# Two transformer layers on one core: the second layer's attention rebuilt on strips of TensorE

## The chip, the cores and the metric

One NeuronCore of a Trainium2 chip. The metric is the device time of one execution in microseconds (us); lower is better. TensorE (PE), VectorE (DVE), ScalarE (ACT), GpSimd (POOL) and the DMA queue of SyncE (SP) are programmed by hand with semaphores.

## What is computed

Eight sequences of 512 tokens and width 512 pass through two conditioned transformer layers, all in float32. Layer 0 has one attention head of width 512 and an MLP; layer 1 has 16 heads of width 32. The part that matters:

```python
# layer 1, for each of 8 sequences (B, N, C = 8, 512, 512; H, D = 16, 32)
xn = layer_norm(x) * (1 + scale_msa) + shift_msa
q, k, v = xn @ Wq, xn @ Wk, xn @ Wv            # split into 16 heads
q = q * cos + rotate_half(q) * sin             # the same for k
attn = softmax(einsum('bhnd,bhmd->bhnm', q, k) * D ** -0.5)
x = x + gate_msa * (einsum('bhnm,bhmd->bhnd', attn, v) @ Wo)
x = x + gate_mlp * (gelu(xn2 @ W1) @ W2)
```

rotate_half takes the odd elements of a head, negated, and then the even ones.

## The kernel before, in words

There are four stages, PA (attention 0), PB (MLP 0), PC (attention 1) and PD (MLP 1). Each goes over the eight sequences: the first and the last are written out, the six between are a hardware loop (over_sequences, L251). Between the stages x goes through HBM (x_after_a, b, c).

**Products.** A float32 product is made of three float32r products (L1048 to L1053): each operand is split into a high part (rounded to float32r) and a low part (the rest), and high x high, high x low and low x high are summed in PSUM. XH and XL are the parts of the normalised, transposed x; C_W holds the parts of Wq, Wk, Wv and Wo.

**Stage PC, one sequence** (c_body on each engine):

- Projections: 12 units of 12 products, `project`, four token tiles each for Q, K and V, tokens on partitions. VectorE multiplies Q and K with cos and sin (L731 to L735), GpSimd adds the two (L446).
- For each head, VectorE's `stack` (L743) writes high and low parts side by side as 96 columns (L751, L754), TensorE transposes them (L1284), ScalarE copies them out (L972). A score matmul then contracts over 96 rows (high x high, low x high, high x low together), a single float32r matmul of 128x512 (L1303), 4 per head. VectorE takes the row maximum of each (L762), makes minus the maximum (L769), TensorE transposes it to a row (L1291), and it becomes row 97 of Q for the transposed scores (L1313), 4 per head.
- ScalarE takes exp of the transposed scores (L1008, and rounded to float32r at once in L1007 for tiles 0 and 2; for tiles 1 and 3 VectorE rounds, L804). GpSimd subtracts for the low part (L458), four 128x512 tiles per head. TensorE multiplies both parts with a stack of V's low part, ones and V's high part (96 columns, L1321 and L1322), so that the denominators come in the same PSUM tile. ScalarE copies 64 rows out (L991), VectorE adds them to the others (L777).
- Denominators: each head's row goes to HBM (L336); when four heads are there, they come back compact (L341), VectorE inverts them (L783), they go to HBM and come back broadcast to 32 rows per head (L343, L347). VectorE multiplies (L788), ScalarE makes the high part (L995) and VectorE the low part (L793), and the output product with Wo (`out_product`) follows, then the gate (L870), the residual on GpSimd (L430) and the store.

The order on TensorE is written out by hand: in the turn of head h stand the transposed scores of h, the values of h-1 and the scores of h+2. The order between two sequences is: output products, transposes of the next x (L1101), projections of Q of the next sequence, then the rest. Every engine's queue has its own hand-written order, and an instruction waits for semaphore counts.

In PSUM there are eight banks of 512 columns: two for scores, three for transposed scores, one for values, two for transposes.

The conditioning products of the first layer's setup (`mod_products`, L1066 to L1076) already run as float32 matmuls of 128 rows on four 32-column strips. Each float32 matmul leaves two records in the trace.

## Time and profile before

| | us |
|---|---|
| median of 3 runs | 3264.49 (3261.94 to 3266.05) |
| profiled execution | 3269.22 |
| its span, first to last instruction | 3267.4 |
| TensorE / VectorE / ScalarE / GpSimd busy | 3050.4 / 1706.0 / 1320.0 / 1015.5 |
| mean granted TensorE clock | 0.975 |

The page has the busy time of each engine, the span in slices, the DMA queues, the chain of work that ended last, and groups of instructions by line with their mean duration. Busy times are averages over the four stages. A TensorE matmul's record contains its pipeline latency, so neighbouring records overlap: the distance of starts is what one costs.

### The profile page before, as it was taken

The numbers are of one execution on the slowest core, as the hardware profiler recorded it, in microseconds if no ns is written. First come the engines' busy times: TensorE is split into PE (matmuls) and PEld (weight loads), VectorE is DVE, ScalarE is ACT, GpSimd is POOL, SyncE is SP. The second block draws the span as 40 slices with busy tenths as digits, with TensorE's granted clock in tenths as the row PEclk, the third lists the DMA queues.
The fourth block names the chain that finished last, engine by engine and source line by source line (L and its number), as shares of the span: only waits on it lengthen the run. The fifth ranks groups of instructions, "written<-read, shape, count | busy, mean of one in ns | idle before, by whom it ended". The sixth has DMA issues, their size and how long they took to land.

```text
span 3267.4 us, 43225 instructions
## 1 busy us (share of the span) xinstructions
PE 3050.4 (93%) x14077; PEld 2353.4 (72%) x14077; DVE 1706.0 (52%) x3194; ACT 1320.0 (40%) x2341; POOL 1015.5 (31%) x777
## 2 busy tenths in 40 slices
PE   7999999999999999898989898989897999999998
PEld 5888877888888887565656565756564788888887
DVE  5444444422222225979697979787887522212221
ACT  2323322333223232847483837474656222222221
POOL 0110100110011112758584848475766000000000
PEclk9999999999999999999999999999999999999999
DMA  5321133200111112010101010001010411111100
GB/s 187 120 83 42 67 111 108 82 14 29 42 42 42 42 55 68 8 49 21 37 21 36 24 33 24 33 24 33 24 34 26 146 43 42 42 42 42 42 29 14
DMA packets 130509, 163.51 MB, mean 50 GB/s; under 512 B 40656, under 2 KB 57272, under 8 KB 130376
## 3 DMA queue, kind: packets, MB, share of 16 engines
q1 hardware_dynamic: 130376, 162.05, 14.7%
q8 instruction: 45, 0.74, 0.1%
q14 instruction: 88, 0.72, 0.1%
HBM read 127.88 MB, written 34.14 MB: 50 GB/s over the span
## 4 chain that ended last, share of the span: by engine, by line
PE 59%; issue 18%; POOL 12%; DVE 7%; ACT 2%; DMA 1%; SPq 0%; POOLq 0%; ACTq 0%; DVEq 0%
PE psum L1051 19%; PE psum L1053 18%; PE psum L1052 18%; POOL pe_operands L458 9%; DVE row_max_heads L762 2%; POOL work L446 2%; POOL work L430 1%; PE psum L1101 1%; DVE pe_operands L804 1%; DVE pe_operands L751 1%; DVE pe_operands L680 1%; DVE work L777 1%; PE psum L1075 1%; DMA weight_stage<-in_W 0%; ACT work L889 0%
## 5 line engine op out<-in xcount | busy, mean ns | idle before, releaser
L1051 PE MATMUL psum<-pe_operands 128*128 128x512 f32 x3200 | 1264.6, 395 | 37.9 <-DVE pe_operands L680 11.9
L1052 PE MATMUL psum<-pe_operands 128*128 128x512 f32 x3200 | 1250.8, 391 | 0.0
L1053 PE MATMUL psum<-pe_operands 128*128 128x512 f32 x3200 | 1250.1, 391 | 0.0
L458 POOL TENSOR_TENSOR pe_operands<-work,pe_operands 128x512 fp32r<-128x512 f32 x512 | 686.9, 1367 | 248.8 <-DVE pe_operands L804 129.2
L1051 PEld LDWEIGHTS psum<-pe_operands 128*128 128x128 f32 x3200 | 604.2, 189 | 186.7 <-issue 16.9
L680 DVE TENSOR_TENSOR pe_operands<-work,pe_operands 128x512 fp32r<-128x512 f32 x256 | 187.8, 734 | 1012.1 <-ACT pe_operands L950 1012.1
L1053 PEld LDWEIGHTS psum<-pe_operands 128*128 128x128 f32 x3200 | 603.4, 189 | 128.0
L1052 PEld LDWEIGHTS psum<-pe_operands 128*128 128x128 f32 x3200 | 604.7, 189 | 122.5
L430 POOL TENSOR_TENSOR work<-work 128x512 f32<-128x512 f32 x128 | 167.8, 1335 | 707.8 <-DVE work L707 403.3
L762 DVE TENSOR_REDUCE row_max_heads<-psum 128x1 f32<-128x512 f32 x512 | 336.7, 681 | 17.0 <-PE psum L1303 13.4
L1008 ACT ACTIVATE work<-psum 128x512 f32<-128x512 f32 x512 | 298.9, 616 | 26.8 <-PE psum L1313 25.4
L1303 PE MATMUL psum<-pe_operands 96*128 96x512 f32 x512 | 216.4, 478 | 72.0 <-DVE row_max_heads L762 50.9
L1321 PE MATMUL psum<-pe_operands 128*96 128x512 f32 x512 | 226.8, 443 | 44.3 <-DVE work L777 44.3
L947 ACT ACTIVATE work<-psum 128x512 f32<-128x512 f32 x128 | 76.5, 598 | 472.9 <-PE psum L1053 472.9
L416 POOL TENSOR_TENSOR rstd<-var_eps,minus_half 128x4 f32<-128x4 f32 x32 | 34.9, 1090 | 743.0 <-DVE var_eps L565 743.0
L947 ACT ACTIVATE work<-psum,vectors_T 128x512 f32<-128x512 f32 x128 | 87.8, 686 | 429.9 <-PE psum L1053 429.9
L972 ACT ACTIVATE pe_operands<-psum 96x512 fp32r<-96x512 f32 (+1 forms) x384 | 225.7, 592 | 86.6 <-PE psum L1284 83.2
L1303 PEld LDWEIGHTS psum<-pe_operands 96*128 96x128 f32 x512 | 95.4, 200 | 191.6 <-DVE row_max_heads L762 158.0
L1322 PE MATMUL psum<-pe_operands 128*96 128x512 f32 x512 | 212.9, 416 | 0.0
L1313 PE MATMUL psum<-pe_operands 97*128 97x512 f32 x512 | 205.2, 447 | 4.1 <-DVE pe_operands L797 2.8
L889 ACT ACTIVATE work<-psum,ln_shift,ln_scale 128x512 f32<-128x512 f32 x128 | 93.6, 776 | 207.1 <-PE psum L1101 188.3
L1321 PEld LDWEIGHTS psum<-pe_operands 128*96 128x96 f32 x512 | 87.9, 172 | 108.4 <-DVE work L777 86.3
(95 smaller groups left out, 2744.3 us busy)
## 6 DMA issues: line engine op xcount, KB each, us to landing
work<-in_x SPq DMA_DIRECT2D x16, 1024.0 KB, 6.8
work<-x_after_a SPq DMA_DIRECT2D x16, 1024.0 KB, 6.8
weight_stage<-in_W SPq DMA_DIRECT2D x64, 256.0 KB, 2.9
work<-x_after_b SPq DMA_DIRECT2D x16, 1024.0 KB, 5.7
work<-x_after_c SPq DMA_DIRECT2D x16, 1024.0 KB, 5.7
conditioning_weights<-in_Wc SPq DMA_DIRECT2D x6, 2048.0 KB, 11.9
work<-gates SPq DMA_DIRECT2D x32, 256.0 KB, 6.3
x_after_a<-work SPq DMA_DIRECT2D x8, 1024.0 KB, 4.3
```

What stands on the lines that cost most here:

```text
L458: pool.tensor_tensor(PTL[h % 2][:, t], PE[t], PTH[h % 2][:, t].bitcast(F32), ALU.subtract).then_inc(c_pl, 1)
L680: dve.tensor_tensor(HL[j % 4], HID[j % 4], HH[j % 4].bitcast(F32), ALU.subtract).then_inc(m_lo[phase], 1)
L762: dve.reduce_max(MX1[:, h % 3, s:s + 1], PS[:, e % 2, :], AX.X).then_inc(c_max, 1)
L972: act.activation(dst, PS[0:rows, 6 + T_USE[h, what] % 2, :], ACT.Identity).then_inc(t_evac, 1)
L1008: act.activation(PE[t], PS[:, 2 + e % 3, :], ACT.Exp, scale=SCALE1).then_inc(c_exp, 1)
L1051: pe.matmul(out, xh, wh, start=start, stop=False)
L1052: pe.matmul(out, xh, wl, start=False, stop=False)
L1053: return pe.matmul(out, xl, wh, start=False, stop=stop)
L1303: pe.matmul(PS[:, e % 2, :], QT[h % 3][0:96, P * s:P * s + P], KT[h % 3][0:96], start=True, stop=True).then_inc(c_s, 1)
L1313: pe.matmul(PS[:, 2 + e % 3, :], KT[h % 3][0:97, P * t:P * t + P], QT[h % 3][0:97], start=True, stop=True).then_inc(c_st, 1)
L1321: pe.matmul(PS[0:96, 5, :], v, PTH[h % 2][:, t], start=t == 0, stop=False)
L1322: mm = pe.matmul(PS[0:96, 5, :], v, PTL[h % 2][:, t], start=False, stop=t == TT - 1)
```

## The change

Stage PC is written anew; the other stages keep their code.

- Q and K are projected transposed (dimensions on partitions, four heads of 32 rows per unit of 12 products). The rotation is a product with a transposed cos table, a `stream_shuffle` of the 32 rows of each head, a product with sin on GpSimd and an addition on GpSimd. QK holds float32 values; nothing is split or transposed per head.
- Scores are true float32 matmuls with 32 contraction rows, head h of four on row strip h, each to a bank of its own (`scores`). Transposed scores are the same with exchanged operands, plus a float32r matmul of a ones matrix and the row of minus maxima on the same strip (`scores_t`).
- ScalarE's exp and VectorE's maximum work on pairs of banks (128x1024). Probabilities PT and V stay float32; values are float32 matmuls on four column strips (`attend`). GpSimd sums probabilities over token tiles, a float32 matmul with ones on column strips gives the denominators (`denominators`), with three tiles added up in fewer matmuls.
- Six banks rotate as three pairs through an order RING made at build time; bank 7 takes one unit (of Q, K, V or output O), bank 6 the values.
- The loop has 16 steps per sequence (four groups of four heads, four token tiles each). In step c stand scores of the next group, half a unit, transposed scores of this group, the other half, the values of step c-1. The output product, the gate and the residual of sequence n-1 lie inside sequence n, and so do the last head group's denominators; the projections of the first two head groups of n+1 lie at the end of n.
- The queue of SP is reordered to match; the denominators go from SBUF to SBUF in four DMAs per group and then as before through HBM.

The diff, cut to its core (the removed c_body lines are those printed above):

```diff
+ROTATE_HALF = [2 * d + 1 for d in range(HD // 2)] + [2 * d for d in range(HD // 2)]
+UNITS = [("V", 2), ("Q", 2), ("K", 2), ("V", 3), ("O", 0), ("Q", 3), ("K", 3), ("O", 1),
+         ("O", 2), ("Q", 4), ("K", 4), ("O", 3), ("Q", 5), ("K", 5), ("V", 4), ("V", 5)]
+STEPS = len(UNITS)
+def ring_order():
+    order = []
+    for c in range(STEPS):
+        g, t = divmod(c, TT)
+        order += [("S", c, 0), ("S", c, 1), ("T", c, 0), ("T", c, 1)]
+        if c == 0 or (t == 1 and g > 0):
+            order.append(("D", g - 1))
+        if c in (5, 6):
+            order.append(("X", c - 5))
+        if t == TT - 1:
+            order.append(("M", g + 1))
+    return order + [None]
+RING = ring_order()
+RING_FIRST = [("S", c, i) for c in range(-TT, 0) for i in range(2)] + [("M", 0)]
+PAIRS = 3
...
+            def denominators(n, g):
+                turn = KC * n + g
+                sp.wait_ge(c_sev, turn + 1)
+                for q in range(HG):
+                    sp.dma_start(DEN[HD * q:HD * q + HD, g % 2], SUMS[HD * q:HD * q + 1, :].rearrange("o (j i) -> o j i", i=S // HD)).then_inc(c_den, 16)
+                sp.wait_ge(c_deni, turn + 1)
+                sp.dma_start(inv_rows[g % 2].rearrange("q (j i) -> (q j) i", i=S // HD), DENI[:, g % 2]).then_inc(c_denst, 16)
+                sp.wait_ge(c_denst, 16 * (turn + 1))
+                for q in range(HG):
+                    sp.dma_start(RC[HD * q:HD * q + HD], inv_rows[g % 2, q].partition_broadcast(HD)).then_inc(c_rcld, 16)
+            def store(phase, n):
+                dst = tokens(x_out[phase], n)
+                sp.wait_ge(res_done, TT * (seq(phase, n) + 1))
+                sp.dma_start(dst, XRES).then_inc(stored, 16)
+            def c_body(phase, n, first, last):
+                nxt = after(phase, n, last)
+                load_ln(*nxt)
+                if not first:
+                    denominators(n - 1, KC - 1)
+                denominators(n, 0)
+                if last:
+                    for j in range(2):
+                        load_unit(W_FIRST[PD] + j)
+                denominators(n, 1)
+                if not first:
+                    store(phase, n - 1)
+                    load_residual(phase, n)
+                denominators(n, 2)
+                if last:
+                    denominators(n, KC - 1)
+                    for j in range(2, 4):
+                        load_unit(W_FIRST[PD] + j)
+                    store(phase, n)
+                    load_residual(*nxt)
...
+                def sum_01(g, half):
+                    heads = slice(2 * half, 2 * half + 2)
+                    if half == 0:
+                        since(pool, c_sum, KC * n + g)
+                    pool.wait_ge(c_exp, 2 * STEPS * n + 2 * (TT * g + 1) + half + 1)
+                    pool.tensor_tensor(SUMB[:, heads], PT[:, 0, heads], PT[:, 1, heads], ALU.add).then_inc(c_s01, 1)
+                def sum_23(g):
+                    for half in range(2):
+                        heads = slice(2 * half, 2 * half + 2)
+                        pool.wait_ge(c_exp, 2 * STEPS * n + 2 * (TT * g + 3) + half + 1)
+                        pool.wait_ge(c_pv, STEPS * n + TT * g + 3)
+                        pool.tensor_tensor(PT[:, 2, heads], PT[:, 2, heads], PT[:, 3, heads], ALU.add).then_inc(c_s23, 1)
...
+                for c in range(STEPS):
+                    g, t = divmod(c, TT)
+                    if t == 0 and g > 0:
+                        sum_23(g - 1)
+                    kind, i = UNITS[c - 1] if c > 0 else ("", 0)
+                    if kind == "O" and not first:
+                        add_residual(phase, n - 1, [i])
+                    if kind in ("Q", "K") and not (last and i >= KC):
+                        rope(i, int(kind == "K"))
+                    if t in (2, 3):
+                        sum_01(g, t - 2)
+                    if c == 3:
+                        rstd(seq(*nxt))
+                if last:
+                    add_residual(phase, n)
...
+                def rotate(i, x, bank):
+                    u = 2 * KC * n + 2 * i + x
+                    dve.wait_ge(c_qk, u + 1)
+                    since(dve, c_rope, u - 1)
+                    since(dve, c_st, 2 * STEPS * n + 2 * TT * (i - KC + 1))
+                    dve.tensor_tensor(QK[:, i % KC, x], PS[:, bank, :], COS_T, ALU.mult)
+                    dve.stream_shuffle(ROT[x], PS[:, bank, :], ROTATE_HALF).then_inc(c_shuf, 1)
+                def maximum(c, pair):
+                    g, t = c // TT + 1, c % TT
+                    half = slice(2 * pair, 2 * pair + 2)
+                    bank = 2 * ring_pair(("S", c, pair))
+                    if t == 0 and pair == 0:
+                        since(dve, c_mm, KC * n + g - 1)
+                    dve.wait_ge(c_s, 2 * STEPS * n + 2 * (c + TT) + pair + 1)
+                    dve.reduce_max(MX1[:, g % 2, t, half], PS[:, bank:bank + 2, :], AX.X).then_inc(c_max, 1)
...
+                for c in range(STEPS):
+                    g, t = divmod(c, TT)
+                    if not (last and g == KC - 1):
+                        maximum(c, 0)
+                        maximum(c, 1)
+                        if t == TT - 1:
+                            minus_max(g + 1)
+                    if c == 0:
+                        if not first:
+                            normalise(n - 1, 2)
+                        ln_moments(seq(*nxt), range(1))
+                    if c == 1:
+                        if not first:
+                            low(n - 1, 2)
+                        ln_moments(seq(*nxt), range(1, 2))
+                    if c == 2:
                         ln_moments(seq(*nxt), range(2, TT))
                         ln_variance(seq(*nxt))
-                    if h == H - 1 and nxt:
+                    if c == 3 and not first:
+                        normalise(n - 1, 3)
+                    if c == 4:
                         ln_norm(seq(*nxt))
-                if nxt:
-                    split_x(seq(*nxt))
-                invert(KC - 1)
-                if not last:
-                    rope(n + 1, range(2))
-                normalise(KC - 1)
-                low(KC - 1)
+                    if c == 7:
+                        split_x(seq(*nxt), range(2))
+                    if c == 8:
+                        normalise(n, 0)
+                        split_x(seq(*nxt), range(2, KC))
+                    if c == 12:
+                        normalise(n, 1)
+                    if c == 13:
+                        low(n, 1)
+                    kind, i = UNITS[c]
+                    if unit_used(c, first, last):
+                        if kind == "O":
+                            gated(n - 1, i, 7)
+                        elif kind != "V":
+                            rotate(i, int(kind == "K"), 7)
+                    if c == 1 and not first:
+                        invert(n - 1, 3)
+                    if c == 3 and not first:
+                        low(n - 1, 3)
+                    if c in (6, 10, 14):
+                        invert(n, (c - 6) // TT)
+                    if c == 12:
+                        low(n, 0)
+                    if last and c in (9, 10):
+                        if c == 9:
+                            dve.wait_ge(c_qk, 2 * KC * B)
+                        split_chunk(PD, c - 9)
...
+                for c in range(STEPS):
+                    g, t = divmod(c, TT)
+                    if t == 1 and not (first and g == 0):
+                        if g == 0:
+                            evacuate_o(n - 1, KC - 1)
+                            evacuate_sums(n - 1, KC - 1, 2 * ring_pair(("D", -1)))
+                        else:
+                            evacuate_o(n, g - 1)
+                    if t == 2 and g > 0:
+                        evacuate_sums(n, g - 1, 2 * ring_pair(("D", g - 1)))
+                    exponential(c, 0)
+                    exponential(c, 1)
+                    kind, i = UNITS[c]
+                    if kind == "V" and unit_used(c, first, last):
+                        evacuate_v(i, 7)
+                    if t == TT - 1 and not (last and g == KC - 1):
+                        evacuate_m(g + 1)
+                    if c in (5, 6):
+                        evacuate_y(*nxt, range(2 * (c - 5), 2 * (c - 4)), [2 * ring_pair(("X", k // 2)) + k % 2 for k in range(KC)])
+                    if c in (6, 7):
+                        split_x(*nxt, (phase, n), range(2 * (c - 6), 2 * (c - 5)))
+                    if c in (0, 3) and not first:
+                        normalised_hi(n - 1, 2 + (c == 3))
+                    if c in (12, 13):
+                        normalised_hi(n, c - 12)
...
+                def unit_begin(c):
+                    before = c - 1
+                    while before >= 0 and not unit_used(before, first, last):
+                        before -= 1
+                    if before >= 0:
+                        pe.wait_ge(*unit_read(n, before))
+                    else:
+                        pe.wait_ge(c_vev, TT * n + 2)
+                    unit(c, range(2))
...
+                def scores(g, t, bank):
+                    pe.wait_ge(c_rope, 2 * (KC * n + g) + 2)
+                    q, k = QK[:, g % KC, 0], QK[:, g % KC, 1]
+                    for h in range(HG):
+                        rows = slice(HD * h, HD * h + HD)
+                        mm = pe.matmul(PS[:, bank[h // 2] + h % 2, :], q[rows, P * t:P * t + P], k[rows, :], start=True, stop=True)
+                        if h % 2:
+                            mm.then_inc(c_s, 1)
+                def scores_t(g, t, bank):
+                    if t == 0:
+                        pe.wait_ge(c_mr, KC * n + g + 1)
+                    q, k = QK[:, g, 0], QK[:, g, 1]
+                    for h in range(HG):
+                        rows = slice(HD * h, HD * h + HD)
+                        pe.matmul(PS[:, bank[h // 2] + h % 2, :], k[rows, P * t:P * t + P], q[rows, :], start=True, stop=False)
+                    for h in range(HG):
+                        rows = slice(HD * h, HD * h + HD)
+                        mm = pe.matmul(PS[:, bank[h // 2] + h % 2, :], ONES_R[rows, :], MR[rows, :], start=False, stop=True)
+                        if h % 2:
...
+                def attend(n, c):
+                    g, t = divmod(c, TT)
+                    pe.wait_ge(c_exp, 2 * STEPS * n + 2 * c + 2)
+                    if g == 0:
+                        pe.wait_ge(c_vev, TT * n + max(t + 1, 2))
+                    if t == 0:
+                        since(pe, c_oev, KC * n + g)
+                    for h in range(HG):
+                        cols = slice(HD * (HG * g + h), HD * (HG * g + h) + HD)
+                        mm = pe.matmul(PS[HD * h:HD * h + HD, 6, :], VF[:, t, cols], PT[:, t, h], start=t == 0, stop=t == TT - 1)
+                    mm.then_inc(c_pv, 1)
...
+                def denominators(n, g, bank):
+                    pe.wait_ge(c_s01, 2 * (KC * n + g) + 2)
+                    parts = [SUMB, PT[:, 2]]
+                    if g < KC - 1:
+                        pe.wait_ge(c_s23, 2 * (KC - 1) * n + 2 * g + 2)
+                    else:
+                        parts.append(PT[:, 3])
+                    for i, part in enumerate(parts):
+                        for h in range(HG):
+                            mm = pe.matmul(PS[HD * h:HD * h + HD, bank, :], ONES[:], part[:, h], start=i == 0, stop=i == len(parts) - 1)
+                    mm.then_inc(c_sum, 1)
...
+                for c in range(STEPS):
+                    g, t = divmod(c, TT)
+                    used = unit_used(c, first, last)
+                    if not (last and g == KC - 1):
+                        scores(g + 1, t, [pair_free(("S", c, i)) for i in range(2)])
+                    if used:
+                        unit_begin(c)
+                    scores_t(g, t, [pair_free(("T", c, i)) for i in range(2)])
+                    if used:
+                        unit(c, range(2, KC))
+                    if c > 0:
+                        attend(n, c - 1)
+                    elif not first:
+                        attend(n - 1, STEPS - 1)
+                        denominators(n - 1, KC - 1, pair_free(("D", -1)))
+                    if t == 1 and g > 0:
+                        denominators(n, g - 1, pair_free(("D", g - 1)))
+                    if c in (5, 6):
+                        bank = pair_free(("X", c - 5))
+                        transpose_x(*nxt, range(2 * (c - 5), 2 * (c - 4)), (bank, bank + 1))
+                    if t == TT - 1 and not (last and g == KC - 1):
+                        transpose_m(g + 1, pair_free(("M", g + 1)))
+                if last:
```

## Rows read from the trace of the kernel before

**Rows 1.** The page: busy time of each engine over the span, share, instructions.

```profile
PE 3050.4 (93%) x14077; PEld 2353.4 (72%) x14077; DVE 1706.0 (52%) x3194; ACT 1320.0 (40%) x2341; POOL 1015.5 (31%) x777
```

**Rows 2.** Windows: start:end, length, busy us of five engines, clock, DMA share, GB/s.

```profile
1452.00:1609.00 157.00, 138.87 (x658) 96.32 (x657) 129.68 (x254) 93.44 (x177) 102.42 (x78) 0.95 0.10 30
1797.00:1803.40 6.40, 5.57 (x30) 3.34 (x29) 6.21 (x13) 5.18 (x10) 5.23 (x5) 1.00 0.00 1
1263.00:2551.00 1288.00, 1123.05 (x5295) 777.83 (x5296) 1060.23 (x2058) 754.46 (x1418) 828.41 (x624) 0.95 0.10 32
```

**Rows 3.** The chain that ended last, 1766 to 1923 us: start, us, what.

```profile
1805.78 1.29 POOL pe_operands L458
1807.07 1.14 issue
...
1884.54 15.60 issue
```

**Rows 4.** Waits in stage PC: who waited for whom, us in total, times, longest.

```profile
POOL pe_operands L458 <- DVE pe_operands L804: 129.2, 144, 1.2
POOL pe_operands L458 <- ACT work L1008: 118.7, 24, 15.2
```

**Rows 5.** Timeline of PE around a conditioning product: start us, us, engine, line.

```profile
498.04 0.39 PE L1051 MATMUL psum<-pe_operands 128*128 128x512 f32 x1
...
499.17 0.39 PE L1053 MATMUL psum<-pe_operands 128*128 128x512 f32 x1
499.49 1.93 PE L1075 MATMUL psum<-conditioning_weights,silu_T 128*32 128x512 f32 x16
501.35 0.50 PE L1051 MATMUL psum<-pe_operands 128*128 128x512 f32 x1
501.69 0.40 PE L1052 MATMUL psum<-pe_operands 128*128 128x512 f32 x1
```

**Rows 6.** Timeline of PE at 97 us, two conditioning products in a row.

```profile
96.97 3.64 PE L1075 MATMUL psum<-conditioning_weights,cos_sin 128*32 128x512 f32 x32
```

**Rows 7.** Groups by line, PE transposes: shapes, count, busy us, mean ns, idle before.

```profile
L1284 PE MATMUL psum<-identity_r,pe_operands 128*96 128x128 f32 x1024 | 107.4, 232 | 0.0
L1101 PE MATMUL psum<-identity,work 128*128 128x128 f32 x512 | 75.0, 295 | 28.8 <-DVE work L574 21.2 <-issue 6.9 <-ACT work L889 0.7
L1291 PE MATMUL psum<-identity_r,minus_max_r 128*1 128x128 f32 x512 | 54.4, 231 | 0.1
```

**Rows 8.** Groups by line, weight loads of 128 columns.

```profile
L1053 PEld LDWEIGHTS psum<-pe_operands 128*128 128x128 f32 x3200 | 603.4, 189 | 128.0
L1101 PEld LDWEIGHTS psum<-identity,work 128*128 128x128 f32 x512 | 65.7, 153 | 38.6 <-issue 31.8 <-ACT work L889 1.0
```

**Rows 9.** Groups by line on VectorE, ScalarE and GpSimd.

```profile
L762 DVE TENSOR_REDUCE row_max_heads<-psum 128x1 f32<-128x512 f32 x512 | 336.7, 681 | 17.0 <-PE psum L1303 13.4
L1008 ACT ACTIVATE work<-psum 128x512 f32<-128x512 f32 x512 | 298.9, 616 | 26.8 <-PE psum L1313 25.4 <-POOL pe_operands L458 1.4
L430 POOL TENSOR_TENSOR work<-work 128x512 f32<-128x512 f32 x128 | 167.8, 1335 | 707.8 <-DVE work L707 403.3 <-DVE work L668 275.0 <-DVE work L870 27.0
L495 DVE TENSOR_TENSOR pe_operands<-weight_stage,pe_operands 128x1024 fp32r<-128x1024 f32 x46 | 56.4, 1225 | 1.6
```

**Rows 10.** The chain that ended last, at the end of stage PC.

```profile
2527.25 2.77 DMA inverse_rows<-denominators_inv
...
2531.34 2.00 DMA work<-inverse_rows
...
2534.74 0.69 DVE pe_operands L793
```

**Rows 11.** Timeline at the start of stage PC: last residual of PB, first product.

```profile
1276.28 1.26 POOL L430 TENSOR_TENSOR work<-work 128x512 f32<-128x512 f32 x1
...
1263.98 0.47 PE L1051 MATMUL psum<-pe_operands 128*128 128x512 f32 x1 [1.76 <-DVE pe_operands L580]
```

**Rows 12.** Timeline of PE at the transposes of the next x.

```profile
1414.14 1.94 PE L1101 MATMUL psum<-identity,work 128*128 128x128 f32 x8 [3.45 <-issue]
```

More of the change, by code:

```diff
@@ L872, in _ @@
+                if last:
+                    normalise(n, 2)
+                    low(n, 2)
+                    invert(n, 3)
+                    normalise(n, 3)
+                    low(n, 3)
+                    for t in range(TT):
+                        gated(n, t, t)
             for phase in range(4):
```

759 lines of the change are left out of this document (288 added, 471 removed).

## The prediction

> **What bounds the kernel now.** The page first: TensorE is busy 93% of the span, VectorE 52%, GpSimd 31% [rows 1]. This is an average over four stages, so I split the span by stage. The second attention (stage C) runs from 1263 to 2551 us, 1288 us, in a span of 3267; in it TensorE is busy 1123 us, idle 165, at a granted clock of 0.95, and one middle sequence takes 157 us with VectorE at 130, GpSimd at 102 and ScalarE at 93 [rows 2]. One turn of the head loop takes 6.40 us, in which VectorE is busy 6.21 and GpSimd 5.23 [rows 2]. The chain of waits inside the loop is not TensorE's: it alternates pieces of the GpSimd subtraction L458 (1.3 us each, four per head) with ScalarE issue, and between two sequences it has a stretch of 15.6 us with no GpSimd work [rows 3]. GpSimd waits for VectorE's cast L804 129 us and for ScalarE's exponential L1008 119 us [rows 4]. So the head loop is a ring of VectorE, GpSimd and ScalarE in which each head costs 5.2 us of GpSimd and 6.2 of VectorE; TensorE is dragged along. 16 heads make 102 of the 157 us.
>
> How much TensorE work is in a sequence? Products run 0.226 us apart (498.04 to 499.17 us, five steps) [rows 5]. A sequence has 192 of them in projections and the output, and 64 + 64 + 128 for scores, transposed scores and values: 448 x 0.226 = 101 us. Transposes (128 + 64 + 16) at 0.105, 0.106 and 0.146 us add 22 at most [rows 7]. 120 of 157 us: TensorE alone wouldn't need what the loop takes.
>
> **TensorE after the change, per sequence.** Projections and output are the same 192 products: 43.4 us. The rest becomes float32 matmuls of 128x512 on strips, four at a time: 16 groups of scores, 16 of transposed scores, 16 of values, and 9 for the denominators (two parts for three head groups, three for the last) = 57 groups. The kernel before has such groups on column strips, in the conditioning products: 16 matmuls (32 records, two per float32 matmul) take 3.64 us [rows 6]; an inserted run of 8 delays the products around it from 0.45 to 2.52 us (499.17 to 501.69), 2.07 us [rows 5]. I solve the two for the group: (3.64 less a drain of some 0.2) / 4 = 0.86 us, and 2.07 - 2 x 0.86 = 0.35 us for going to the strips and back, 0.175 each way. 57 x 0.86 = 49.0 us. Each transposed score group also gets four float32r matmuls with the ones row (the maximum), one product's time if the strips run together: 16 x 0.226 = 3.6. A step passes five times between kinds of strips (values to scores, scores to unit, unit to transposed scores, back, unit to values): 80 x 0.175 = 14.0. Transposes: 16 of x at 0.146 and 16 of the maximum at 0.106 [rows 7] = 4.0. Gone are the 128 transposes of Q and K and the 128 hi/lo value products. Sum 114.0 us, 7.1 per step.
>
> **The other engines.** VectorE: 32 maxima over 128x1024. 128x512 takes 681 ns, 128x1024 in L495 takes 1225 [rows 9]: 39 us. Eight rotations (a product and a shuffle, each put at 0.69 as the nearest 128x512 rows) 11, layernorm, splits, gating and normalising 19: 69 us. ScalarE: 32 exponentials over 128x1024; 512 takes 616 ns, so between 0.9 and 1.23, I take 1.1: 35 us, and 28 others of 0.6 to 0.8: 53 in all. GpSimd at 1335 ns per 128x512 [rows 9]: 16 rope operations, 14 sums of two such tiles each, 4 residuals: 64 us. All three lie below 114, so they cost only where they are late. The shuffle doesn't occur before; at nothing or at double, VectorE is still at 64 or 75 us.
>
> **Where they are late.** Three PSUM pairs rotate. Scores end 1.0 us into a step and are visible at about 1.2; the first maximum ends at 2.4, and the transposed scores need its pair just when TensorE has finished half a unit (2.4): 0.15 us per step, 2.4 per sequence. The next scores need the second maximum (3.7) and the first exponential (about 5.1) against a start at 7.1: covered by two us. In-order queues do bite in places: at step 4 the layernorm (four operations, 2.9 us) stands between the maxima and the gating that frees bank 7, and unit 5 on TensorE waits for it: 1.5 us. At steps 3 and 13 VectorE's low() waits for ScalarE's high part, and behind it stand the rotation and the next maxima: 1.3 us. ScalarE's evacuation of x at step 6 waits for transposes at the end of that step, with exponential 7 behind it; that has 2 us to spare. I add 1.6 for what I have not placed: 6.8, so a sequence is 120.8, say 121 us.
>
> SyncE: 16 copies of a denominator row per sequence to HBM go, 4 loads per head group inside the core come, the inverse still takes store and broadcast. They are spread over two steps (14 us) where the chain needs about 9 (2.8 + 2.0 + loads) [rows 10]. Store and residual load of the sequence before now stand behind the second group's denominators, and next x behind the third's; it lands about a step before its statistics. The residual additions move into the loop on GpSimd, where 50 us are free.
>
> **Start and end of the stage.** The last residual of the stage before ends on GpSimd at 1277.5 us while TensorE starts at 1264 [rows 11]. The new rope needs GpSimd behind it: four operations, 5.3 us, then four rounds of scores with two maxima each (2.45) and one rotation, 11.2, and the maximum's transpose, 1.2: step 0 runs from about 1295, 31 us after 1264. The first sequence lacks 4 output units, a denominator group and values (saves 10.9 + 3.6, less 4.8 because the transposed scores then wait for the maximum anyway); the last lacks 6 units and 4 score groups (16 + 4, less 2.6). Its end: denominators 3.6, copy 0.8, load 2.0, inverse 0.3, store 2.77, broadcast 1.3 + 2.0, normalising, high and low 2.1 [rows 10], 15 us to the end of the last low(), against 2535.4 now. So the stage is 8 x 121 + 31 - 9.7 - 17.4 + 15 = 987 us, against 1264 to 2535.4 = 1271.4. Saved: 284 us. What follows (output, residual, store, weights of the next stage) keeps its order.
>
> The profiled execution took 3269.2 us, 4.7 more than the median. 3269.2 - 284 = 2985, less 4.7: 2980. The clock of 0.95 in stage C comes with pauses of 3.5 us before the transposes of x, which then run at 1.2 GHz (eight in 1.94 us) [rows 12]; in the new order they are gone, which may give back 1% of the stage. I take 5 of it: **2975 us**.
>
> **The unshown price.** No row before has row strips (32 rows, 128 weight columns). Floor: as column strips, 0.86. Ceiling: one after another, 4 x 0.86 = 3.44. I take the floor, since the two differ only in which side of the array is cut, and the column rows show the full factor of four. A milder bound is the weight load: two loads of 128 columns per matmul, 0.153 each on average in L1101 [rows 8], are 1.22 us per group if they queue, and the ones row adds 4 x 0.189 [rows 8].
> The Trainium skill (TensorE: Matmul & The Clock Gate, "Measured speedup vs the span model") gives 3.07 as the gain of four row strips; that speaks against my floor, and by it a group would take 4/3.07 of one matmul, 1.12 us, and the whole as an estimate 3040 us. No run here shows it yet.
>
> **Rivals.**
> A. Weight loads of row strips queue. Scores go from 0.86 to 1.22, transposed scores from 1.09 to 1.98: 1.25 x 16 = 20 us per sequence, 160 in all: 3135 at the full price; half of it hidden, 3055. For: the loads are four times as wide as those of column strips. Against: in the product stages 0.189 loads hide fully within 0.226 [rows 5, 8]. The skill's figure above would land between.
> B. Two strips at a time: 32 groups x 0.86 more plus 3.6 = 31 us per sequence, +249: 3224, still 1.2% faster.
> C. Four row strips run one after another. 32 x 2.58 + 16 x 0.68 = 93 us per sequence, +747: 3720, slower. It decides from a row group of about 2.0 us on (289 us spread over 256 groups above 0.86). Against it: column strips.
> D. Waits pace the step: if each step loses 1 us more (a maximum delayed behind rotations, pair by pair), +128: 3103. VectorE's 69 of 121 speaks against a bigger loss.
> E. Quarter-filled strips don't hold the clock at 2.4 GHz. The conditioning products, short as they are, ran at the spacing of the full clock around them [rows 5]. At 1.2 GHz for half of the stage: +480, slower, 3455.
>
> **Chances.** The forecast (0.86 to 1.0 per row group) 0.62; A 0.17; D 0.06; B 0.05; C 0.07; E 0.03. Faster 0.90, slower 0.10, nothing in between to speak of: 0.2% is 6.5 us, about what a measurement of this kernel can tell from none, and no case lands there. The range leaves out B, C, E and the worst of A: from 2870 (no stalls, 54 us, and half the price of the strip changes, 56) to 3120.
>
> **What would show it.** Score matmuls of four strips starting together, groups 0.86 to 1.0 us; a middle sequence of 115 to 125 us; TensorE over 90% busy in stage C at clock 1.00; GpSimd out of the chain; VectorE near 70, ScalarE 53, GpSimd 64 us per sequence; waits before transposed scores on the maximum of 0.1 to 0.3 us. A row group over 1.2 us shows A, four in a staircase C. If groups are short but sequences exceed 130 us, my list of late places is wrong.

## The result and the profile after

Changed kernel: 3002.4 us, median of 4 runs (3001.1 to 3008.6), against 3264.0 (3261.9 to 3266.1) of the kernel before on the same chip: ratio 0.9202, 95% interval 0.9186 to 0.9218. The forecast was 2975, 27 us lower. The profiled execution took 3001.1 us with a span of 2999.3, against 3269.2 and 3267.4: 268.1 us less.

The page's busy times (as in [rows 1]), then the chain that ended last by engine:

```profile
PE 2884.8 (96%) x14845; PEld 2035.8 (68%) x14845; DVE 1239.0 (41%) x1910; ACT 950.9 (32%) x1415; POOL 685.7 (23%) x441
...
PE 88%; DVE 4%; issue 2%; ACT 2%; DMA 1%; POOL 1%; SPq 1%; DVEq 0%; ACTq 0%; POOLq 0%
```

Windows of one middle sequence and of stage C (columns as in [rows 2]), which now runs from 1265.1 us (how this start is found stands with the start of the stage below) to the end of its last low() at 2268.4:

```profile
1699.00:1821.00 122.00, 117.54 (x744) 55.42 (x736) 72.14 (x95) 46.98 (x60) 61.37 (x35) 0.99 0.11 37
1265.00:2268.00 1003.00, 939.71 (x5940) 446.48 (x5940) 584.28 (x762) 380.04 (x486) 493.44 (x284) 0.99 0.12 38
```

Denominators of a sequence's last head group, in the chain that ended last (start us, us, what); the five between are left out:

```profile
1421.18 2.58 PE psum L1404 x24
...
2153.98 2.58 PE psum L1404 x24
```

(2153.98 - 1421.18) / 6 = 122.1 us per sequence, where it was 157; forecast 121. TensorE is busy 117.5 of 122 us, VectorE 72 (forecast 69), ScalarE 47 (53), GpSimd 61 (64), the clock 0.99. GpSimd has left the chain of the loop: none of its work stands in it between 1421 and 2154 us. Stage C takes 1003.3 us against 1271.4: all 268 us come from it.

Timeline of PE, one step of the loop (start us, us, engine, line). Six products follow each strip group but the last; the first of them is shown:

```profile
1738.32 1.14 PE L1363 MATMUL psum<-rotated_qk 32*128 32x512 f32 x8
1739.39 0.50 PE L1104 MATMUL psum<-pe_operands 128*128 128x512 f32 x1
...
1740.98 1.14 PE L1374 MATMUL psum<-rotated_qk 32*128 32x512 f32 x8
1741.54 0.81 PE L1377 MATMUL psum<-minus_max_rows,ones_r 32*128 32x512 f32 x4
1742.28 0.50 PE L1104 MATMUL psum<-pe_operands 128*128 128x512 f32 x1
...
1743.85 1.07 PE L1391 MATMUL psum<-probabilities_T,values 128*32 128x512 f32 x8
1744.84 1.14 PE L1363 MATMUL psum<-rotated_qk 32*128 32x512 f32 x8
```

A step without denominators or transposes is 6.52 us. Scores (L1363) give way to products after 1.07 us, forecast 0.86 and one change of 0.175; transposed scores with the ones row take 1.30, forecast 0.86 + 0.226 + 0.175 = 1.26; values 0.99. Row strips cost what column strips cost [rows 6].

Two waits of more than 1 us stand in a middle sequence, and two small ones (0.79 and 0.30 us). The first, at step 6, timelines of PE and of ACT:

```profile
1704.05 1.09 PE L1156 MATMUL psum<-identity,work 128*128 128x128 f32 x8
1707.01 1.14 PE L1363 MATMUL psum<-rotated_qk 32*128 32x512 f32 x8 [1.86 <-issue]
...
1709.04 0.63 PE L1104 MATMUL psum<-pe_operands 128*128 128x512 f32 x1
```

```profile
1704.97 1.45 ACT L939 ACTIVATE work<-psum,ln_shift,ln_scale 128x512 f32<-128x512 f32 x2 [3.03 <-PE psum L1156]
1706.31 0.59 ACT L1033 ACTIVATE work<-psum 128x512 f32<-128x512 f32 x1
```

The next scores need the PSUM pair in which the denominators lie. Only L1033, ScalarE's copy of the sums, frees it, and it stands behind the evacuation of the next x (L939), which waits for transposes that TensorE does after the denominators. The scores start 0.11 us after L1033 ends. "issue" is printed as their releaser; that L1033 is the real one I read from code and times, and E6 shows it. After the pause the products' records last 0.63 us instead of 0.39, the granted clock's lower level (1.2 GHz). That is so in four of the eight sequences (granted clock 0.79 from 1707 to 1715 us); in the other four, behind pauses of 1.7 to 2.05 us, the clock holds (1.00 from 1829.6 to 1837):

```profile
1829.63 1.14 PE L1363 MATMUL psum<-rotated_qk 32*128 32x512 f32 x8 [1.85 <-issue]
...
1831.50 0.40 PE L1104 MATMUL psum<-pe_operands 128*128 128x512 f32 x1
```

The second, at steps 3 and 4, timelines of DVE, POOL and PE, in order of time:

```profile
1806.58 2.39 POOL L517 TENSOR_TENSOR probability_sums<-probabilities_T 128x1024 f32<-128x1024 f32 x1
1806.95 2.05 DVE L822 TENSOR_SCALAR minus_max<-row_max_heads 128x16 fp32r<-128x16 f32 x1
...
1810.44 5.13 POOL L525 TENSOR_TENSOR probabilities_T<-probabilities_T 128x1024 f32<-128x1024 f32 x2
...
1811.58 1.79 DVE L848 TENSOR_TENSOR pe_operands<-work,pe_operands 128x512 fp32r<-128x512 f32 x1 [1.99 <-ACT pe_operands L1039]
1813.29 2.34 DVE L816 TENSOR_REDUCE row_max_heads<-psum 128x2 f32<-128x1024 f32 x2
1814.55 1.14 PE L1374 MATMUL psum<-rotated_qk 32*128 32x512 f32 x8 [1.51 <-DVE row_max_heads L816]
```

The transposed scores wait for a maximum that stands behind low() (L848), as forecast for step 3. But low() takes 1.79 us where the same kind of operation elsewhere takes 0.69, and L822, 16 numbers per partition, takes 2.05: it ends at 1809.00, GpSimd's sum at 1808.97.

Start of the stage, timelines of POOL and PE:

```profile
1270.10 0.77 PE L1104 MATMUL psum<-pe_operands 128*128 128x512 f32 x1 [6.94 <-DVE ones L796]
1278.56 1.29 POOL L507 TENSOR_TENSOR work<-work 128x512 f32<-128x512 f32 x1
1283.92 1.14 PE L1363 MATMUL psum<-rotated_qk 32*128 32x512 f32 x8 [3.02 <-POOL rotated_qk L509]
1289.51 1.14 PE L1363 MATMUL psum<-rotated_qk 32*128 32x512 f32 x8
1293.53 1.14 PE L1363 MATMUL psum<-rotated_qk 32*128 32x512 f32 x8
...
1301.88 1.53 PE L1363 MATMUL psum<-rotated_qk 32*128 32x512 f32 x8
```

Step 0's scores start at 1301.9, 36.8 us after the start of the stage; forecast 31. The start is put where the first product could have run, 0.83 us behind the start of VectorE's split of x (1264.24), the distance that it had before (1263.15 to 1263.98). The product itself waits until 1270.1 for VectorE's constants (L796). GpSimd's rope follows the last residual as forecast. The rounds of scores after it come 4.0 us apart, not 2.8: between two rounds TensorE has a unit of 12 products, which takes 2.95 us behind the scores' 1.07, and it doesn't wait. The first round takes 5.6, with products at the lower clock behind the pause of 3.02 us. The maxima don't space the rounds: in E9 two of them take 0.49 us instead of 2.36, and the rounds are as far apart. Timeline of PE of E9:

```profile
1289.23 1.14 PE L1363 MATMUL psum<-rotated_qk 32*128 32x512 f32 x8
...
1293.25 1.14 PE L1363 MATMUL psum<-rotated_qk 32*128 32x512 f32 x8
...
1297.26 1.14 PE L1363 MATMUL psum<-rotated_qk 32*128 32x512 f32 x8
```

Only from the last of these rounds to step 0 do scores, maxima, minus the maximum and its transpose run one after another, 4.3 us.

### The profile page after: what moved, and what is told of

Same layout as the page of the kernel before. It is cut to its first block, busy times and chain, and to the rows that moved or that the text cites. A ratio compares the mean times of both kernels' runs of the same rounds, so it can differ in the third digit from the quotient of the medians.

```text
span 2999.3 us, 39206 instructions
## 1 busy us (share of the span) xinstructions
PE 2884.8 (96%) x14845; PEld 2035.8 (68%) x14845; DVE 1239.0 (41%) x1910; ACT 950.9 (32%) x1415; POOL 685.7 (23%) x441
## 4 chain that ended last, share of the span: by engine, by line
PE 88%; DVE 4%; issue 2%; ACT 2%; DMA 1%; POOL 1%; SPq 1%; DVEq 0%; ACTq 0%; POOLq 0%
PE psum L1104 25%; PE psum L1106 23%; PE psum L1105 23%; PE psum L1374 4%; PE psum L1363 4%; PE psum L1391 4%; PE psum L1404 2%; PE psum L1156 2%; PE psum L1377 1%; DVE row_max_heads L816 1%; DVE pe_operands L760 1%; PE psum L1128 1%; ACT work L939 1%; DVE pe_operands L660 1%; POOL work L490 1%
## 5 line engine op out<-in xcount | busy, mean ns | idle before, releaser
L816 DVE TENSOR_REDUCE row_max_heads<-psum 128x2 f32<-128x1024 f32 x256 | 301.4, 1219 | 241.9 <-PE psum L1363 240.9
L1056 ACT ACTIVATE probabilities_T<-psum 128x1024 f32<-128x1024 f32 x256 | 248.3, 1023 | 462.4 <-PE psum L1377 462.4
L490 POOL TENSOR_TENSOR work<-work 128x512 f32<-128x512 f32 x128 | 174.4, 1380 | 735.5 <-DVE work L787 403.5
L994 ACT ACTIVATE work<-psum 128x512 f32<-128x512 f32 x128 | 76.6, 598 | 471.8 <-PE psum L1106 471.8
L507 POOL TENSOR_TENSOR work<-work 128x512 f32<-128x512 f32 x64 | 84.1, 1313 | 410.7 <-DVE work L806 410.7
L1363 PE MATMUL psum<-rotated_qk 32*128 32x512 f32 x1024 | 147.5, 645 | 24.7 <-issue 15.5
L1374 PE MATMUL psum<-rotated_qk 32*128 32x512 f32 x1024 | 147.3, 645 | 22.7 <-DVE row_max_heads L816 16.2
L997 ACT ACTIVATE pe_operands<-work 128x512 fp32r<-128x512 f32 x256 | 161.9, 632 | 8.1
L517 POOL TENSOR_TENSOR probability_sums<-probabilities_T 128x1024 f32<-128x1024 f32 x64 | 151.4, 2371 | 8.4 <-PE psum L1404 8.4
L939 ACT ACTIVATE work<-psum,ln_shift,ln_scale 128x512 f32<-128x512 f32 x128 | 92.8, 776 | 171.2 <-PE psum L1156 171.2
L1391 PE MATMUL psum<-probabilities_T,values 128*32 128x512 f32 x1024 | 136.4, 605 | 2.5 <-ACT work L1028 1.5
L486 POOL TENSOR_TENSOR work<-work 128x512 f32<-128x512 f32 x32 | 44.4, 1387 | 378.1 <-ACT work L1010 378.1
L525 POOL TENSOR_TENSOR probabilities_T<-probabilities_T 128x1024 f32<-128x1024 f32 x48 | 116.0, 2435 | 31.4 <-PE psum L1391 30.7
```

The costliest lines, as they stand in the source:

```text
L490: pool.tensor_tensor(XRES[:, t], XRES[:, t], tmp[t % len(tmp)], ALU.add).then_inc(res_done, 1)
L816: dve.reduce_max(MX1[:, g % 2, t, half], PS[:, bank:bank + 2, :], AX.X).then_inc(c_max, 1)
L994: act.activation(HID[j % 4], PS[:, 4 + j % 2, :], ACT.Gelu, bias=bias).then_inc(m_gelu[phase], 1)
L997: act.activation(HH[j % 4], HID[j % 4], ACT.Identity).then_inc(m_hi[phase], 1)
L1056: act.activation(PT[:, t, 2 * pair:2 * pair + 2], PS[:, bank:bank + 2, :], ACT.Exp, scale=SCALE1).then_inc(c_exp, 1)
L1363: mm = pe.matmul(PS[:, bank[h // 2] + h % 2, :], q[rows, P * t:P * t + P], k[rows, :], start=True, stop=True)
```

## The experiments

One label is one kernel. E1 to E3 ask what paced the old ring, E4 and E5 what row strips cost, E6 to E11 where the new loop waits. Where a single time is given it is one execution; the kernel before took 3263 to 3267 us on the same chips. In the cuts of code the semaphore increments at the ends of lines are left out, and "..." stands for lines left out.

**E1, b_pool.** In the kernel before, GpSimd's subtraction on 64 of 512 columns:

```diff
-pool.tensor_tensor(PTL[h % 2][:, t], PE[t], PTH[h % 2][:, t].bitcast(F32), ALU.subtract)
+pool.tensor_tensor(PTL[h % 2][:, t, 0:64], PE[t][:, 0:64], PTH[h % 2][:, t, 0:64].bitcast(F32), ALU.subtract)
```

> The old kernel; GpSimd's subtraction of the low part of the probabilities covers only 64 of 512 columns (the rest of the low part is left out). It asks which engine paced the old head loop. Theory (VectorE, at 6.2 of 6.4 us per head, would pace it alone): at most 0.2 us per head, 3235 to 3265 us. Rival (GpSimd's 5.2 us and the waits around it were the pace): heads fall to TensorE's 5.6 us, about 3160 us.

Measured: 3109.3 us, 153 less, more than either theory (at most 30, and about 100). In this kernel TensorE is busy 95% of the stretch from 1300 to 2300 us, where it was 88%.

**E2, b_pool_max.** E1 and the row maxima on 64 columns (the `+` line of E3).

> As the last one, and VectorE's row maximum reads only 64 of 512 columns (the rest of the maximum is left out). VectorE falls from 6.2 to about 4.4 us per head, GpSimd to 1. Theory (the old loop was held by VectorE, GpSimd and ScalarE, not by TensorE): heads fall from 6.4 to 5.2 to 5.6 us, 3110 to 3160 us. Rival (TensorE was the bound all along, and the new kernel is faster because it gives TensorE less to do): above 3220 us.

Measured: 3094.7 us, another 15; a little below the theory's 3110, and far from the rival's 3220. The changed kernel is 92 us below this, so the two engines that held the old loop don't make up the whole gain.

**E3, b_max.** The row maxima alone, GpSimd untouched:

```diff
-dve.reduce_max(MX1[:, h % 3, s:s + 1], PS[:, e % 2, :], AX.X)
+dve.reduce_max(MX1[:, h % 3, s:s + 1], PS[:, e % 2, 0:64], AX.X)
```

> The kernel before, whose row maxima in the second attention read 64 of the 512 columns of each score tile (the maxima, and so the result, are those of a part of the row); GpSimd's work is unchanged. Theory: GpSimd's chain of additions and residual work was the pace of the ring, and VectorE followed it, so 1.8 us less of VectorE work per head buys next to nothing: 3240 to 3265 us. Rival: VectorE's 6.2 us per head was the pace, as the prediction counted it beside GpSimd's 5.2: about 3160 us.

Measured: 3262.0 us, nothing. Groups of DVE by line from 1300 to 2300 us (count, busy us, mean ns, idle before), first of the kernel before, then of E3, then of E1:

```profile
L762 DVE TENSOR_REDUCE row_max_heads<-psum 128x1 f32<-128x512 f32 x422 | 277.4, 681 | 13.5 <-PE psum L1303 10.6
L804 DVE CAST pe_operands<-work 128x512 fp32r<-128x512 f32 x207 | 123.6, 597 | 11.3 <-ACT work L1008 10.8
```

```profile
L804 DVE CAST pe_operands<-work 128x512 fp32r<-128x512 f32 x210 | 185.4, 883 | 29.9 <-ACT work L1008 29.8
...
L762 DVE TENSOR_REDUCE row_max_heads<-psum 128x1 f32<-128x64 f32 x425 | 82.3, 214 | 13.3 <-PE psum L1303 9.8
```

```profile
L804 DVE CAST pe_operands<-work 128x512 fp32r<-128x512 f32 x236 | 98.9, 419 | 20.1 <-ACT work L1008 20.0
```

In E3 the maxima shrink by 195 us (277.4 to 82.3), and the cast, whose work is unchanged, grows from 597 to 883 ns; without GpSimd's load (E1) it takes 419. So VectorE's 6.21 us per head [rows 2] were not all its work but partly its waiting for GpSimd: GpSimd's chain was the pace. E1 takes away both GpSimd's own time and what it holds VectorE up by; these two were not separated.

**E4, a_one_strip.** All four score matmuls on one strip, so that they can't run together:

```diff
-rows = slice(HD * h, HD * h + HD)
+rows = slice(0, HD)
```

> The new kernel with the four score matmuls of a step all on the first row strip (the heads' own rows are left out: all four use those of the first). Theory (four strips run together at 0.86 us, one strip costs four times that): 128 groups times 2.58 us, +330 us, 3330 us, which is slower than the kernel before. Rival (a step has slack on TensorE or the strips don't really run together): less than +60 us.

Measured: 3513.7 us, 509 more than E6's control. Timeline of PE:

```profile
1726.54 3.70 PE L1363 MATMUL psum<-rotated_qk 32*128 32x512 f32 x8
1730.16 0.50 PE L1104 MATMUL psum<-pe_operands 128*128 128x512 f32 x1
...
1737.16 3.70 PE L1363 MATMUL psum<-rotated_qk 32*128 32x512 f32 x8
1740.78 0.80 PE L1104 MATMUL psum<-pe_operands 128*128 128x512 f32 x1
1741.38 0.63 PE L1105 MATMUL psum<-pe_operands 128*128 128x512 f32 x1
```

3.62 us in place of 1.07: 128 x 2.55 = 326 us, the theory's price (330), and the rival is out. The other 180 us, which neither theory had, I put down to the clock: behind most such groups the products run at the lower level (0.63 us records), and from 1265 to 2780 us the granted clock is 0.84 instead of 0.99. As an estimate, 0.15 of these 1515 us is 227, more than enough; what of it TensorE spent waiting anyway was not measured.

**E5, a_scores_twice.** Each score matmul once more, into the same bank with start=True:

```diff
+for h in range(HG):
+    rows = slice(HD * h, HD * h + HD)
+    pe.matmul(PS[:, bank[h // 2] + h % 2, :], q[rows, P * t:P * t + P], k[rows, :], start=True, stop=True)
```

> The new kernel with every score group issued twice (the second overwrites the first). Theory (TensorE is the bound in every step): 128 groups times 0.86 us, +110 us, 3110 us. Rival (waits on the maximum and the exponential pace the step, so that TensorE has slack): less than +50 us.

Measured: 3092.5 us, 88 more than the control, between the theory's 110 and the rival's 50 and nearer to the theory. Timeline of PE:

```profile
1773.18 1.14 PE L1363 MATMUL psum<-rotated_qk 32*128 32x512 f32 x8
1774.15 1.04 PE L1366 MATMUL psum<-rotated_qk 32*128 32x512 f32 x8
1775.11 0.50 PE L1104 MATMUL psum<-pe_operands 128*128 128x512 f32 x1
```

The first product comes 1.93 us after the scores, 0.86 later than with one group: the forecast's floor for a row group. By E4, 3.62 less the change of kind of 0.2 is 3.4 for four in a row, so four strips gain 3.4 / 0.86, about 4. A middle sequence takes 133.65 us, 11.5 more than in the changed kernel where 16 x 0.86 = 13.8 were added: the other 2.2 us go into waits that were there before.

**E6, a_control and a_sums_first.** The changed kernel itself, and its copy of the sums one step earlier, ahead of the evacuation of x:

```diff
-if t == 2 and g > 0:
+if t == 2 and g > 1:
     evacuate_sums(n, g - 1, 2 * ring_pair(("D", g - 1)))
 exponential(c, 0)
 exponential(c, 1)
...
+if c == 5:
+    evacuate_sums(n, 0, 2 * ring_pair(("D", 0)))
```

> The new kernel unchanged, as the measure for the three that follow on the same chip: 3002 us, within 6.

> The new kernel; in step 5 ScalarE copies the first head group's denominators out before it evacuates the next x, and no longer at the head of step 6. Theory (the 1.86 us stop of TensorE before the scores of step 6 is the wait for the PSUM pair of the denominators, whose copy stands behind two evacuations on ScalarE, and the half clock after it is its echo): 1.9 to 3 us per sequence, 15 to 24 us less. Rival (the stop has another cause, or moves to the next wait): within 5 us of the control.

Measured: control 3004.3 us, ratio 0.9194 (0.9177 to 0.921); sums first 2981.8, ratio 0.9127 (0.9111 to 0.9144): 22.4 us less, 2.8 per sequence. Timeline of PE at the place:

```profile
1699.61 1.09 PE L1158 MATMUL psum<-identity,work 128*128 128x128 f32 x8
1700.64 1.14 PE L1365 MATMUL psum<-rotated_qk 32*128 32x512 f32 x8
1701.71 0.50 PE L1106 MATMUL psum<-pe_operands 128*128 128x512 f32 x1
1702.05 0.40 PE L1107 MATMUL psum<-pe_operands 128*128 128x512 f32 x1
```

Pause and half clock are both gone. The sequences take 119.2 us each; those of the changed kernel take 121.1 to 121.3 where the clock holds at this place and 122.5 to 122.7 where it falls. So the pause costs 2.0 us in each sequence, and the lower clock 1.4 in four of eight. This is the fastest version of the study that leaves no work out.

**E7, a_unit_whole.** Unit of products in one piece, transposed scores behind it (not in two halves around them):

```diff
 if used:
     unit_begin(c)
+    unit(c, range(2, KC))
 scores_t(g, t, [pair_free(("T", c, i)) for i in range(2)])
-if used:
-    unit(c, range(2, KC))
```

> The new kernel; both halves of a unit stand between scores and transposed scores, so a step passes four times between kinds of strips and not five, and the maximum has 1.4 us more. Theory (a change costs 0.175 us and the wait for the maximum 0.1): 118 steps with a unit, 20 to 30 us less. Rival (the exponential now starts 1.4 us later, and the next scores wait for its PSUM pair): no gain, or up to 30 us more.

Measured: 3022.0 us, ratio 0.925 (0.9233 to 0.9266), 17.7 slower than the control. Waits of PE from 1300 to 2250 us (us, times, longest):

```profile
PE psum L1363 <- issue: 25.9, 42, 2.1
PE psum L1363 <- ACT probabilities_T L1056: 24.3, 42, 2.1
```

Moved behind the whole unit, the transposed scores pass their delay on to the exponential, and the next scores wait for its PSUM pair, 1.1 us for that in the changed kernel: the split order is worth its strip changes.

**E8, a_hi3_first.** At step 3 ScalarE writes the high part ahead of its copy of the maxima:

```diff
+if c == 3 and not first:
+    normalised_hi(n - 1, 3)
 if t == TT - 1 and not (last and g == KC - 1):
     evacuate_m(g + 1)
...
-if c in (0, 3) and not first:
-    normalised_hi(n - 1, 2 + (c == 3))
+if c == 0 and not first:
+    normalised_hi(n - 1, 2)
```

> The changed kernel, whose ScalarE writes the high part of the sums at step 3 ahead of its copy of the row maxima, and nothing else. Theory: the waits of 1.5 us at steps 3 and 4, which come from low() waiting for the high part behind that copy, shrink by the copy's time of about 1.1 us in each of 8 sequences: 9 to 12 us less than 3004. Rival: the scores wait for VectorE's low() itself, 1.8 us long, and nothing moves (0 to 3 us).

Measured: 3004.7 us, ratio 0.9203 (0.9188 to 0.9218): nothing against the control. Timelines of POOL and DVE:

```profile
1810.69 5.12 POOL L525 TENSOR_TENSOR probabilities_T<-probabilities_T 128x1024 f32<-128x1024 f32 x2
1810.72 2.90 DVE L848 TENSOR_TENSOR pe_operands<-work,pe_operands 128x512 fp32r<-128x512 f32 x1 [0.88 <-ACT pe_operands L1039]
```

low() starts 1.1 us earlier (0.03 against 1.14 us after the start of GpSimd's L525) and ends where it did, 2.93 us after that start in both kernels. My theory named the wrong wait: low() doesn't wait for ScalarE's place in the queue but for the first of GpSimd's two sums. The rival's result is right, its reason (low() is long in itself) isn't.

**E9, a_small_max_sum.** The changed kernel with maxima and GpSimd's sums on 64 columns:

```diff
-dve.reduce_max(MX1[:, g % 2, t, half], PS[:, bank:bank + 2, :], AX.X)
+dve.reduce_max(MX1[:, g % 2, t, half], PS[:, bank:bank + 2, 0:64], AX.X)
-pool.tensor_tensor(SUMB[:, heads], PT[:, 0, heads], PT[:, 1, heads], ALU.add)
+pool.tensor_tensor(SUMB[:, heads, 0:(S if first else 64)], PT[:, 0, heads, 0:(S if first else 64)], PT[:, 1, heads, 0:(S if first else 64)], ALU.add)
-pool.tensor_tensor(PT[:, 2, heads], PT[:, 2, heads], PT[:, 3, heads], ALU.add)
+pool.tensor_tensor(PT[:, 2, heads, 0:64], PT[:, 2, heads, 0:64], PT[:, 3, heads, 0:64], ALU.add)
```

> The changed kernel, whose row maxima in the second attention read 64 of 512 columns and whose GpSimd additions cover 64 of 512 columns (maxima and denominators are those of a part of the row). Theory: the new ring is bound by TensorE, so relieving the two other engines gives back only the few places where a step waits: 0 to 40 us less than 3004, not below 2965. Rival D of the prediction: the steps are paced by the other engines, and 100 us or more go.

Measured: 2974.1 us, 30 less. Groups of DVE, 1300 to 2250 us:

```profile
L848 DVE TENSOR_TENSOR pe_operands<-work,pe_operands 128x512 fp32r<-128x512 f32 x32 | 22.0, 687 | 85.6 <-ACT pe_operands L1039 85.6
...
L822 DVE TENSOR_SCALAR minus_max<-row_max_heads 128x16 fp32r<-128x16 f32 x31 | 7.9, 253 | 3.2
```

With short sums low() takes 687 ns (964 in the changed kernel) and L822 253 (1198), and the transposed scores wait for maxima 2.4 us in all where they waited 16.2 (1300 to 2250 us). The new loop is TensorE's: near half of VectorE's busy time removed and 200 us of GpSimd's, and 1% gained.

**E10, a_all and E11, a_best.** Both have E6's and E8's edits, VectorE's constants (L794 to L796) set in the stage before, and on VectorE the gating ahead of the split of x and one low() a step later. a_all adds E7's; a_best loads the residual of the last sequence behind the third head group's denominators instead of ahead of them. VectorE's part:

```diff
-if c == 7:
-    split_x(seq(*nxt), range(2))
...
-    split_x(seq(*nxt), range(2, KC))
...
-if c == 13:
+if c == 14:
...
+if c in (7, 8):
+    split_x(seq(*nxt), range(2 * (c - 7), 2 * (c - 6)))
```

> The new kernel with the edits of a_sums_first and a_unit_whole, the last high part on ScalarE before the evacuation of the maximum in step 3, splits and one low part on VectorE moved behind or away from what TensorE waits for, and the constants set in the stage before. Theory (single waits add up as they were counted): 20 for the first, 20 for the second, 12 for the third, 4 and 3 for the last two, about 60 us less, 2940 us. Rival (each removed wait uncovers the next): less than 30 us less.

> The changed kernel with the mended places together: denominators' copy ahead of the normalised values (measured alone at 22), high part ahead of the maxima's copy, gating ahead of the split of x in steps 7 and 8, constants set before the stage, the last residual load behind the last denominators. Theory: the gains add up to about 40 us, as they lie at different places of a step: 2962 us. Rival: what one place gives is waited for at the next, and less than 25 us go: above 2979 us.

Measured: 2998.8 us, ratio 0.9181 (0.9165 to 0.9198), and 2998.0, ratio 0.9177 (0.9162 to 0.9193). Both are 16 to 17 us slower than E6's edit alone; a_all misses its theory by 59, a_best by 36, and in both the rival's bound holds. Timelines of DVE and POOL of a_best:

```profile
1718.55 3.46 DVE L663 TENSOR_TENSOR pe_operands<-work,pe_operands 128x512 fp32r<-128x512 f32 x2
...
1719.02 5.20 POOL L528 TENSOR_TENSOR probabilities_T<-probabilities_T 128x1024 f32<-128x1024 f32 x2 [2.25 <-PE psum L1398]
```

The split, moved behind the gating of its step, now lies beside GpSimd's sums: 1397 ns each on the mean against 918. In a_best the transposed scores wait for maxima 23 times, 27.8 us, where the changed kernel has 11 and 16.2. At the start the first product comes 3.4 us earlier (1266.7), the scores no earlier (1285.5 against 1283.9), since GpSimd's rope sets them. Which of the moved pieces costs how much of the 16 us wasn't taken apart.

## Why the prediction was right, and where it missed

- **What bounded the kernel.** A ring off TensorE, right. That VectorE's 6.2 us stood in it beside GpSimd's 5.2 was the wrong part: E3 takes 195 us off VectorE's maxima for nothing, E1 some of GpSimd's work for 153 us. VectorE's busy time held its waits for GpSimd.
- **Row groups at the floor of 0.86.** Right: 0.86 by E5. A, B and C are out. The Trainium skill (TensorE: Matmul & The Clock Gate, "Measured speedup vs the span model") has 3.07 for four row strips; by E4 and E5 this case's float32 groups gain about 4, and the measurement decides.
- **114.0 us of TensorE work.** Measured: 16 x 6.52 + 9 x 0.86 + 2 x 1.02 for x and about 1.7 for the maxima = 115.8. The step's strip groups, with their changes, are some 0.1 us longer than forecast.
- **Late places, 6.8.** Of the 122.1 us, 6.3 are left: the size is right by luck. Listed right: the wait behind the low() of step 3, 1.5 us, where 1.3 stood for steps 3 and 13 together; but what lengthens low() is GpSimd (E8), not ScalarE's high part. Listed and not there: 1.5 us for the layernorm at step 4 (its four operations take 1.9 us, not 2.9, and unit 5 doesn't wait) and 0.15 us per step. Wrong: "that has 2 us to spare" for the evacuation of x at step 6. I looked at the exponential behind it, not at the copy of the sums, whose PSUM pair the next scores need. It costs 2.8 us per sequence (E6), pause and clock together, where I had put 1.6 for all that was unplaced.
- **Start of the stage, 31 us.** 36.8, so 5.8 us missed: a round was sized as its maxima (2.45 and a rotation's share), and the units of products that TensorE does between the rounds were put at nothing. They make a round 4.0 us, and the lower clock makes the first 5.6. The end, 15 us: within a few us.
- **Clock.** It holds (0.99), E is out. But the 5 us "given back" were counted twice: the 987 us had been summed from full-clock rows already. And one pause with a lower clock behind it is left, that of step 6.
- **Sum of the miss.** Start 5.8, eight sequences x 1.1 = 9, clock 5, and about 1 that is left for the first and last sequences and the end: 21 us, the difference between 289 forecast and 268.1 measured. The other 6 of 27 are that before's profiled run lay 4.7 us above its median, and after's 1.3 below.
- **Rival D.** Out as a pace: E9 gives 30 us, not 100.

## What to carry to other kernels

Before an evacuation is called hidden, list what stands behind it in its engine's queue and which buffers each of those frees: at step 6 the queue's second entry was the one that TensorE needed. An engine's busy time is not its work: halve the work of one engine at a time, since only that told VectorE's waits from VectorE's pace. Gains counted one by one need not add up: here five edits together gave less than the one of them that took a wait out of an engine's queue. And before a wait is given a cause, shorten that cause and look whether the distance changes, as E9 does for the rounds at the start.

## What the hardware showed that I had not expected

VectorE and GpSimd hold each other up on SBUF data. GpSimd's sums of 128x1024 take 2.37 us and up to 2.79. 16 numbers per partition (L822) take 0.18 us alone and 2.05 beside a sum of GpSimd, ending with it; low() takes 0.69, 1.79 or 2.90 by where it starts within GpSimd's operation. VectorE's operations with a PSUM input keep their time: the maxima 1.22 us, the gating (L831) 0.69. The Trainium skill (SBUF — State Buffer, "Who interferes with whom") says that an instruction of VectorE with two SBUF inputs contends with one of GpSimd that reads SBUF, that one in a 2-port mode contends too, and that the second to issue blocks until the first is done. L848 has two SBUF inputs and agrees: it ends 2.93 us after L525's start wherever it starts, and the first sum of L525 ends 2.38 us after it. L822 has one SBUF input and ends 0.03 us after L517; that it runs in a 2-port mode no run here shows.

The granted clock fell behind a pause of 1.86 us (step 6) in four sequences and held behind the pause at the same place (1.7 to 2.05 us) in the other four. It fell behind groups that keep a single row strip busy for 3.6 us (E4, 0.84 over a middle stretch of 122 us), and held at 0.99 with four strips at a time.
